# Masked adjacency times features: order of the column groups, three row blocks per load in the last group, earlier change of group, last rows shared by three engines

### What does this kernel compute?

```python
def reference(x, adj, L0_gnn_h0, L0_gnn_y):        # x, h0: 5000 x 128, adj: 5000 x 5000, y: 5000 x 16, one-hot
    h = jnp.maximum(_layernorm(x, axis=-1), 0.0)
    a = adj * (y @ y.T)                            # adj where both labels agree, else 0
    row_l1 = jnp.maximum(jnp.sum(jnp.abs(a), axis=1, keepdims=True), 1e-12)
    return x + 0.9 * (a / row_l1) @ h + 0.1 * L0_gnn_h0
```

### What does the change do?

Which columns come when, how much a load carries, and who finishes the rows.

- The groups begin at column blocks 25, 0 and 15 instead of 0, 15 and 30. The cut last block is now in the first group; the widths are 1800, 1920 and 1280.
- In the last group a load carries three row blocks (3840 elements per partition, a full ring buffer) instead of two (2320), twelve times, and then three loads of one block each: 15 loads instead of 20.
- GpSimd finds the negatives of all loads but those of the last row block, and in the last group those of the last two; ScalarE does these.
- At a change of group VectorE does the sums and its scaling behind the first masked block instead of behind the second; ScalarE scales its rows ahead of the first check of the new group instead of behind it.
- After the last group the row sums are inverted in one piece. VectorE finishes rows 6 to 9 and 0 to 2, ScalarE scales rows 3 to 5 and GpSimd adds their base; ScalarE's last sign check comes behind its rows. SyncE stores rows 6 to 9 first and then 0 to 5.
- The parts of h0 are loaded in another order, and y_t is first put into neg instead of m_ring.

```diff
--- before.py
+++ after.py
@@ -18,9 +18,10 @@
 
 
     PER_BANK = 3
+
     GROUP = [15, 15, 10]
+    FIRST = [25, 0, 15]
     NG = len(GROUP)
-    FIRST = [sum(GROUP[:g]) for g in range(NG)]
     WIDTH = [min(N, (FIRST[g] + GROUP[g]) * P) - FIRST[g] * P for g in range(NG)]
     GW = max(WIDTH)
     W1 = F + 1
@@ -29,7 +30,9 @@
     SIGN_COL = 400
 
 
-    CHUNKS = (NB + 1) // 2
+
+    ROWS = [[tuple(range(b, min(b + 2, NB))) for b in range(0, NB, 2)] for _ in range(NG - 1)]
+    ROWS.append([tuple(range(b, b + 3)) for b in range(0, NB - 3, 3)] + [(b,) for b in range(NB - 3, NB)])
     SLOTS = 5
     MR = 6
     NEGS = 3
@@ -39,7 +42,11 @@
     H_PARTS = [(0, 4, 0, 0), (4, 10, 0, 4), (10, 20, 1, 0), (20, 30, 0, 0), (30, 40, 1, 0)]
     H_AT = (-1, -1, 2, 5, 9)
 
+
     PIECES = [(0, 6), (6, GROUP[-1])]
+    ON_ACT = range(3, 6)
+    STORES = [(6, GROUP[-1]), (0, 6)]
+    BASE_ORDER = (2, 3, 0, 1)
     H0_AT = ((0, 15), (0, 18), (1, 3), (1, 6))
     BASE_AT = ((1, 0), (1, 1), (1, 6), (1, 9))
     OUT_AT = 4
@@ -50,17 +57,19 @@
     RC = REM * N // RK
     BIG = 3.0e38
 
-    def blocks_of(c):
-        return list(range(2 * c, min(2 * c + 2, NB)))
-
     def sign_on_act(g, c):
-        return c == CHUNKS - 1 or (g == NG - 1 and c % 4 == 3)
-
-    every = [(g, c) for g in range(NG) for c in range(CHUNKS)]
+        return NB - 1 in ROWS[g][c] or (g == NG - 1 and NB - 2 in ROWS[g][c])
+
+    every = [(g, c) for g in range(NG) for c in range(len(ROWS[g]))]
     place = {gc: q for q, gc in enumerate(every)}
+    home = {(g, b): (place[g, c], s) for g, c in every for s, b in enumerate(ROWS[g][c])}
 
     def masked_by(q):
-        return sum(len(blocks_of(c)) for _, c in every[:q])
+        return sum(len(ROWS[g][c]) for g, c in every[:q])
+
+    def bases_for(g):
+        needed = {b // PART for b in range(FIRST[g], FIRST[g] + GROUP[g])}
+        return 1 + max(n for n in range(B // PART) if BASE_ORDER[n] in needed)
 
     def checks_by(q):
         return sum(1 + sign_on_act(g, c) for g, c in every[:q])
@@ -120,7 +129,17 @@
         l1 = sb("l1", [P, max(GROUP)], F32)
         ps = ctx.enter_context(nc.psum_tensor("ps", [P, 8, 512], F32))
 
-        a_u16 = a_ring[:, :, :, :].bitcast(U16)
+        def by_blocks(row, q):
+            g, c = every[q]
+            nb, w = len(ROWS[g][c]), WIDTH[g]
+            return row[:, 0:nb * w].rearrange("p (b i) -> p b i", i=w)
+
+        def a_of(q):
+            return by_blocks(a_ring[:, q % SLOTS, :, :].rearrange("p b i -> p (b i)"), q)
+
+        def neg_of(q):
+            return by_blocks(neg[:, signs_by(q) % NEGS, :, :].rearrange("p b i -> p (b i)"), q)
+
         label_row = [ps[:, LABEL_BANK + g, :].bitcast(U8)[:, 0:WIDTH[g]] for g in range(NG)]
 
         label_u8 = h_full[:, 1, :, :].rearrange("p b f -> p (b f)").bitcast(U8)[:, 0:N]
...
@@ -210,30 +230,32 @@
             load_x(0)
             sp.dma_start(y_sb[:, :, :], y[:, :, :]).then_inc(y_loaded, 16)
 
-            def store_piece(first, end):
+            def store_last(n):
+                first, end = STORES[n]
                 b = FIRST[NG - 1]
-                sp.wait_ge(rows_ready, end)
+                sp.wait_ge(rows_ready, sum(k not in ON_ACT for at in STORES[:n + 1] for k in range(*at)))
+                if ON_ACT[0] in range(first, end):
+                    sp.wait_ge(out_ready, NG)
                 sp.dma_start(out[:, b + first:b + end, :], out_sb[:, first:end, :]).then_inc(out_stored, 16)
 
             for g, c in every:
                 q = place[g, c]
-                slot, bs, w = q % SLOTS, blocks_of(c), WIDTH[g]
+                bs, w = ROWS[g][c], WIDTH[g]
                 if q >= SLOTS:
                     sp.wait_ge(masked, masked_by(q - SLOTS + 1))
                     sp.wait_ge(checked, checks_by(q - SLOTS + 1))
                     if signs_by(q - SLOTS + 1):
                         sp.wait_ge(neg_made, signs_by(q - SLOTS + 1))
                 j, i = bs[0] * P, FIRST[g] * P
-                sp.dma_start(a_ring[:, slot, 0:len(bs), 0:w],
-                             adj_t[j:j + len(bs) * P, i:i + w].rearrange("(b p) i -> p b i", p=P),
-                             ).then_inc(a_loaded[slot], 16)
+                sp.dma_start(a_of(q), adj_t[j:j + len(bs) * P, i:i + w].rearrange("(b p) i -> p b i", p=P),
+                             ).then_inc(a_loaded[q % SLOTS], 16)
                 if (g, c) == (0, 1):
                     for n in range(1, B // PART):
                         load_x(n)
                     sp.dma_start(rem_adj[:, :], rem[:, :]).then_inc(rem_loaded, 16)
-            for first, end in PIECES:
-                store_piece(first, end)
-            sp.wait_ge(out_stored, 16 * len(PIECES))
+            for n in range(len(STORES)):
+                store_last(n)
+            sp.wait_ge(out_stored, 16 * len(STORES))
             sp.wait_ge(group_stored, 16 * (NG - 1))
 
             def general_path():
...
@@ -310,18 +332,17 @@
 
             def find_negatives(g, c):
                 q = place[g, c]
-                n, nb, w = signs_by(q), len(blocks_of(c)), WIDTH[g]
+                n = signs_by(q)
                 pool.wait_ge(a_loaded[q % SLOTS], 16 * (q // SLOTS + 1))
                 if n >= NEGS:
                     pool.wait_ge(neg_used, n - NEGS + 1)
-                nc.gpsimd.tensor_scalar(neg[:, n % NEGS, 0:nb, 0:w], a_ring[:, q % SLOTS, 0:nb, 0:w], 0.0, -BIG,
-                                        ALU.min, ALU.max).then_inc(neg_made, 1)
+                nc.gpsimd.tensor_scalar(neg_of(q), a_of(q), 0.0, -BIG, ALU.min, ALU.max).then_inc(neg_made, 1)
 
             def add_base(g):
                 nb = GROUP[g]
                 pool.wait_ge(even_rows_ready, rows_before(g + 1, 0))
                 pool.wait_ge(odd_rows_ready, rows_before(g + 1, 1))
-                pool.wait_ge(base_ready, -(-(FIRST[g] + nb) // PART))
+                pool.wait_ge(base_ready, bases_for(g))
                 nc.gpsimd.tensor_tensor(out_sb[:, 0:nb, :], out_sb[:, 0:nb, :], x_sb[:, FIRST[g]:FIRST[g] + nb, :],
                                         ALU.add).then_inc(out_ready, 1)
                 pool.wait_ge(out_ready, g + 1)
@@ -345,6 +366,12 @@
                 if g > 0 and c == OUT_AT:
                     add_base(g - 1)
 
+            pool.wait_ge(last_scaled, len(ON_ACT))
+            pool.wait_ge(base_ready, B // PART)
+            ks = slice(ON_ACT[0], ON_ACT[-1] + 1)
+            bs = slice(FIRST[NG - 1] + ks.start, FIRST[NG - 1] + ks.stop)
+            nc.gpsimd.tensor_tensor(out_sb[:, ks, :], out_sb[:, ks, :], x_sb[:, bs, :], ALU.add).then_inc(out_ready, 1)
+
         @block.scalar
         def _(act):
             act.wait_ge(bad_cleared, 1)
...
@@ -391,23 +419,28 @@
                     nc.scalar.activation(out_sb[:, k, :], acc(k, 0, F), ACT.Copy, scale=recip[:, k:k + 1],
                                          ).then_inc(even_rows_ready, 1)
 
+            def scale_last_rows():
+                act.wait_ge(group_stored, 16 * (NG - 1))
+                act.wait_ge(recip_ready, NG)
+                for k in ON_ACT:
+                    nc.scalar.activation(out_sb[:, k, :], acc(k, 0, F), ACT.Copy, scale=recip[:, k:k + 1],
+                                         ).then_inc(last_scaled, 1)
+
             def check_low_bits(g, c):
                 q = place[g, c]
-                k, nb, w = checks_by(q), len(blocks_of(c)), WIDTH[g]
+                k = checks_by(q)
                 act.wait_ge(a_loaded[q % SLOTS], 16 * (q // SLOTS + 1))
                 if k >= 2:
                     act.wait_ge(checked, k - 1)
-                nc.scalar.activation(junk[k % 2][:, 0:nb * w].rearrange("p (b i) -> p b i", i=w),
-                                     a_u16[:, q % SLOTS, 0:nb, 0:2 * w:2], ACT.Copy,
+                nc.scalar.activation(by_blocks(junk[k % 2], q), a_of(q).bitcast(U16)[:, :, 0:2 * WIDTH[g]:2], ACT.Copy,
                                      accum_out=bad[:, k:k + 1]).then_inc(checked, 1)
 
             def check_signs(g, c):
                 q = place[g, c]
-                k, nb, w = checks_by(q) + 1, len(blocks_of(c)), WIDTH[g]
+                k = checks_by(q) + 1
                 if k >= 2:
                     act.wait_ge(checked, k - 1)
-                nc.scalar.activation(junk[k % 2][:, 0:nb * w].rearrange("p (b i) -> p b i", i=w),
-                                     a_ring[:, q % SLOTS, 0:nb, 0:w], ACT.Relu, scale=-1.0,
+                nc.scalar.activation(by_blocks(junk[k % 2], q), a_of(q), ACT.Relu, scale=-1.0,
                                      accum_out=bad[:, k:k + 1]).then_inc(checked, 1)
 
             def check_remainder():
@@ -421,6 +454,8 @@
                 if H_AT[n] < 0:
                     relu_part(n)
             for g, c in every:
+                if g > 0 and c == 0:
+                    scale_rows(g - 1)
                 check_low_bits(g, c)
                 if (g, c) == (0, 1):
                     find_root(1)
@@ -432,8 +467,8 @@
```

(73 more changed lines are left out.)

### What does the profiler show before the change?

The page is one execution under the profiler, slowest core; times in us unless marked ns, Lnnn a source line. Parts: engine busy times, 40 slices in busy tenths (PEclk is TensorE's granted clock), DMA queues, the critical chain, the costliest instruction groups (busy, mean ns, idle before and its releaser), DMA issues.

```text
span 282.6 us, 10226 instructions
## 1 busy us (share of the span) xinstructions
PE 240.2 (85%) x4653; PEld 231.8 (82%) x4653; DVE 248.4 (88%) x241; ACT 218.9 (77%) x211; POOL 212.1 (75%) x105
## 2 busy tenths in 40 slices
PE   2454898977989998979898699999979799999991
PEld 0154898967989998979898699989979799999891
DVE  0999999998998799899866699999699999898985
ACT  3694899999885668789555578777589999898980
POOL 7098479999999766499999999977586397546440
PEclk9998699999999997999999979999979999999997
DMA  7999999999999999999999999999999999999912
GB/s 184 428 401 402 423 417 414 422 421 349 417 419 417 417 419 415 421 415 421 416 421 418 419 419 419 418 417 418 418 402 355 378 382 356 417 416 414 410 44 93
DMA packets 18106, 109.28 MB, mean 387 GB/s; under 512 B 1304, under 2 KB 1384, under 8 KB 18048
## 3 DMA queue, kind: packets, MB, share of 16 engines
q1 hardware_dynamic: 17072, 103.93, 91.3%
q10 hardware_dynamic: 576, 2.62, 2.3%
q0 software_dynamic: 416, 2.09, 1.8%
HBM read 105.89 MB, written 2.62 MB: 384 GB/s over the span
## 4 chain that ended last, share of the span: by engine, by line
DMA 38%; POOL 19%; PE 16%; DVE 14%; issue 9%; ACT 2%; SPq 0%; POOLq 0%; DVEq 0%; ACTq 0%
DMA a_ring<-adj_t 36%; POOL neg L317 14%; DVE m_ring L609 8%; PE ps L461 7%; PE ps L463 6%; POOL out_sb L325 3%; DVE stats L577 3%; PE ps L495 2%; DMA x_sb<-x 2%; ACT h_full L364 1%; DVE out_sb L654 1%; ACT junk L400 1%; DVE ps L604 1%; POOL rem_same L303 1%; ACT out_sb L391 1%
## 5 line engine op out<-in xcount | busy, mean ns | idle before, releaser
L609 DVE SCALAR_TENSOR_TENSOR m_ring<-ps,label_col,a_ring 128x1920 bf16<-128x1920 uint8 (+2 forms) x118 | 221.4, 1934 | 21.6 <-DMA a_ring<-adj_t 19.6
L461 PE MATMUL ps<-h_sb,m_ring 128*128 128x129 f16 x1560 | 196.5, 224 | 20.2 <-DVE m_ring L609 11.0
L400 ACT ACTIVATE junk<-a_ring 128x3840 uint8<-128x3840 uint16 (+3 forms) x60 | 174.5, 2916 | 43.9 <-DMA a_ring<-adj_t 43.7
L463 PE MATMUL ps<-h_sb,m_ring 128*128 128x128 f16 x1560 | 196.3, 226 | 0.0
L317 POOL TENSOR_SCALAR neg<-a_ring 128x3840 bf16<-128x3840 f32 (+1 forms) x53 | 160.0, 3031 | 45.1 <-DMA a_ring<-adj_t 44.9
L461 PEld LDWEIGHTS ps<-h_sb,m_ring 128*128 128x128 bf16 x1560 | 156.4, 101 | 23.6 <-DVE m_ring L609 13.1
L463 PEld LDWEIGHTS ps<-h_sb,m_ring 128*128 128x128 bf16 x1560 | 154.8, 99 | 0.1
L495 PE MATMUL ps<-h_sb,neg 128*128 128x1 f16 x1440 | 43.5, 163 | 8.9 <-POOL neg L317 8.8
L495 PEld LDWEIGHTS ps<-h_sb,neg 128*128 128x128 bf16 x1440 | 41.3, 96 | 10.3 <-POOL neg L317 10.3
L376 ACT ACTIVATE h_full<-x_sb,shift,rstd 128x128 f32<-128x128 f32 x40 | 15.8, 479 | 0.2 <-DVE shift L598 0.2
L409 ACT ACTIVATE junk<-a_ring 128x2320 uint8<-128x2320 f32 (+2 forms) x7 | 13.3, 1906 | 0.0
(11 more groups left out here) (68 smaller groups left out, 61.6 us busy)
## 6 DMA issues: line engine op xcount, KB each, us to landing
a_ring<-adj_t SPq DMA_DIRECT2D x38, 1920.0 KB, 18.4
a_ring<-adj_t SPq DMA_DIRECT2D x19, 1160.0 KB, 11.0
x_sb<-x SPq DMA_DIRECT2D x4, 640.0 KB, 16.4
h_full<-h ACTq DMA_DIRECT2D x4, 640.0 KB, 9.2
a_ring<-adj_t SPq DMA_DIRECT2D x2, 960.0 KB, 18.0
result<-out_sb POOLq DMA_DIRECT2D x2, 960.0 KB, 10.9
a_ring<-adj_t SPq DMA_DIRECT2D x1, 580.0 KB, 10.0
result<-out_sb SPq DMA_DIRECT2D x1, 384.0 KB, 2.3
```

The source lines that it names most:

```text
L400: nc.scalar.activation(junk[k % 2][:, 0:nb * w].rearrange("p (b i) -> p b i", i=w), a_u16[:, q % SLOTS, 0:nb, 0:2 * w:2], ACT.Copy, accum_ ...
L461: nc.tensor.matmul(acc(k, 0, W1), m, h_sb[:, b, 0:W1], start=(b == 0 and k % PER_BANK == 0), stop=False, skip_group_check=True)
L463: mm = nc.tensor.matmul(acc(k, 0, F), m, h_sb[:, b, W1:W], start=False, stop=(b == NB - 1), skip_group_check=True)
L609: nc.vector.scalar_tensor_tensor(m_ring[:, at % MR, i:i + w], label_row[g][:, i:i + w], label_col[:, b:b + 1], a_ring[:, q % SLOTS, b % 2, ...
```

### How fast was the old version?

| | before |
|---|---|
| time, median of 3 runs | 283.6 us (283.23 to 284.54) |
| the profiled execution's own time, and its span | 284.37 us, 282.6 us |
| DVE busy | 248.4 us (88%) |
| PE busy | 240.2 us (85%) |
| ACT busy | 218.9 us (77%) |
| POOL busy | 212.1 us (75%) |
| moved by DMA | 109.28 MB, 387 GB/s over the span |
| granted TensorE clock, mean | 0.964 |

### What happened to the run time?

Run time went up by 1.2%.

| | before | after |
|---|---|---|
| time, median | 283.59 us (283.23 to 284.54) | 287.14 us (287.06 to 287.47) |
| ratio, 95% interval | | 1.0122 (1.0108 to 1.0135) |
| the profiled execution's own time, and its span | 284.37 us, 282.6 us | 287.06 us, 285.2 us |
| PE busy | 240.2 us | 252.1 us |
| DVE busy | 248.4 us | 246.7 us |

The kernel became 3.55 us slower, 1.2%. The spans differ by 2.6 us only, since the profiled execution of the kernel before was 0.8 us above its median.

What follows compares the result with a forecast made beforehand. The prediction took the transfers to bound the kernel. Its terms summed as 283.6 - 2.5 + 1.0 - 0.5 = 281.6 us, with a range of 279.3 to 284.6 us.

Steps and rivals of the forecast that it cites:

- the earlier change of group and the new order of columns move work which the transfers hide: At the changes of group and in the column order: the moved work hides behind the transfers, counted as 0.
- The other side that I named: After the last change of group: rate stays near 375 GB/s, tail costs 2 us more, 285.6 us; chance of slower 0.17.
- the transfers win back 2.5 us in the last group: After the last change of group: fewer, longer ScalarE passes melt the backlog, winning most of 2.9 us, counted as -2.5 us.
- VectorE trails more behind large loads: Behind the last large load: VectorE's masks trail by a load of three blocks instead of two, counted as +1.0 us.
- the shared last rows save 0.5 us: At the end: VectorE finishes seven rows instead of ten, against a common inversion and ScalarE's sign check, counted as -0.5 us.

### Why was the prediction wrong?

I forecast 281.6 us, range 279.3 to 284.6; the time was 287.14 us.

**The main cause: a hole in the transfers at the first change of group, from two parts of the change that only together cost anything.** The new order of columns puts the cut last block (8 columns) into the first group, and the new code multiplies it as a tile of 128 x 8. Each change of tile shape costs TensorE 0.09 us, about 0.7 us per load: it takes 4.91 us where a load arrives every 4.4 us. So TensorE falls behind and closes the group's sums late; VectorE waits 9.85 us for them. The new order at the change of group makes ScalarE scale its rows, and so wait for those sums, ahead of its check of the new group's first load. That load is held until 129.2 us; with a ring of five buffers the transfers run dry, 202 GB/s from 124 to 130 us and 346 from 130 to 136, where the kernel before had 420 and 414: 4.1 us of transfer lost. The kernel before took 283.6 us and the changed kernel 287.14 us. With the narrow block padded to a whole tile of 128 x 128 and nothing else altered it took 284.0 us, with the old order at the change of group alone 284.13 us, with both 284.24 us. With only VectorE's half of the old order put back it took 287.52 us: ScalarE's half of the new order is enough for the loss. VectorE's half alone was not run.

**The step that failed: that the earlier change of group and the new order of columns move work which the transfers hide, counted as 0.** It cost 3 us. The step looked at what each engine computes there, and not at what holds a ring buffer while the sums are awaited, and it gave the narrow tile no price. Transfers hide a delay only as long as free buffers last. The other side that I named, a rate that stays near 375 GB/s behind the second change of group, did not come either: the rate was 413 there.

**That the transfers win back 2.5 us in the last group: right for the transfers, wrong for the kernel.** 378 and 374 GB/s behind the second change of group became 413 and 414, and ScalarE's 19.95 of 20 us became 15.45. With two-block loads, and ScalarE doing the signs of every fourth load again, the hole was back, 322 and 384 GB/s. In the kernel with the narrow block padded the transfers had 2.3 us less left at 265 us than in the kernel before. But the forecast took the transfers to bound the kernel to its end, and in the last group VectorE did: in the kernel before it waited for loads for only 2.4 us there, the most that any gain in rate could have given, and in the padded kernel it waited for more, 3.9 us. The kernel's time shows nothing of the gain: with the block padded, three-block loads gave 284.0 us and two-block loads 283.59 us, intervals overlapping. This compares the gain in rate and the longer trail behind large loads together.

**That VectorE trails more behind large loads: right, but undersized, 1.0 us forecast and about 2.8 measured.** In the padded kernel, where the hole is gone, the transfers are 2.3 us ahead at 265 us and the masks end 0.50 us later than before, at 274.92 instead of 274.42 us; by an estimate from these two the trail took back 2.8 us. So that term and the gain in rate cancel, instead of leaving 1.5 us. In the changed kernel six blocks were left to mask when the last large load had landed, 8.97 us; in the kernel before three, 4.17 us. Its last large load landed at 268.61 us, 1.64 us earlier than before (270.25 us), but three blocks were still to come behind it instead of one, and the masks ended 3.16 us later, at 277.58 us. Both the hole and the coarse loads are in that figure.

**That the shared last rows save 0.5 us: right.** From the last mask to the end of the span it took 8.18 us before (282.6 - 274.42) and 7.62 us after (285.2 - 277.58), 0.56 us less. VectorE's seven rows took 1.90 us, and ScalarE's check behind its own rows was what VectorE waited for in the end, 0.32 us.

These parts close in the spans: -1.64 (last large load) + 4.80 (masks behind it) - 0.56 (end) = 2.60 us, the difference of 285.2 and 282.6.

What stays open: with the main cause removed some 0.5 to 0.6 us of loss remains (ratios of 1.0023, 1.0018 and 1.0019, all intervals above 1). The large loads may be it, since the kernel with two-block loads shows 1.0004, but the intervals overlap.

### What carries over to other kernels?

At a change of stage, ask of each engine what it holds while it waits. Work that waits for another engine belongs behind the reads that free a ring buffer; the last reader counts, and with VectorE's reads alone moved forward the kernel stayed at 287.52 us. A higher transfer rate is worth at most the time for which the engine that uses the data stood idle for it. And how the ragged edge of a matrix is multiplied is a choice: padded to a full tile TensorE took 4.20 us for a load of the first group, as a narrow tile 4.91 us. Put into the last group of the kernel before, where TensorE was busy for 19.83 of 20 us, the narrow tile made it 294.51 us instead of 283.54 us.

### What did the hardware show that I had not expected?

A matmul with 8 weight columns is no cheaper here than one with 128, 0.22 us each, and it costs on both sides: at the change into the narrow shape and at the change out of it the next matmul starts 0.15 us behind instead of 0.06. The weight loads of the changed kernel show what happens there, though not why:

```profile
102.79 0.10 PEld L499 LDWEIGHTS ps<-h_sb,m_ring 128*128 128x128 bf16 x1
102.99 0.08 PEld L497 LDWEIGHTS ps<-h_sb,m_ring 128*8 128x8 bf16 x1
103.00 0.09 PEld L499 LDWEIGHTS ps<-h_sb,m_ring 128*8 128x8 bf16 x1
103.20 1.05 PEld L532 LDWEIGHTS ps<-h_sb,neg 128*128 128x128 bf16 x30
```

Weight loads of one shape start 0.06 us apart, each while earlier matmuls still run; across the change of shape the load starts 0.20 us after the one before, together with its own matmul. The load itself takes 0.08 us for 8 columns and 0.10 us for 128. The Trainium skill, TensorE: Matmul & The Clock Gate, LDWEIGHTS (loading the stationary operand), makes its time proportional to the columns, P / 1.2 ns: by an estimate from that 7 ns for 8 columns and 107 for 128. For 128 the trace comes near; for 8 it shows 82 to 85 ns on average, and the measurement decides.
